# Keys' weights loaded with the columns, the first split of x shared by two engines, another bank for the first sum, GpSimd making low weights, and new instruction orders

## The edit

The columns (gains, null key and others) are loaded in the same rows as layer 0's keys' weights, by one transfer instead of two; the small network's input is loaded behind the first two query groups. The high parts of the first pair's x are made half on ScalarE and half on VectorE. The first sum of keys and values goes to `bank_p` in place of `bank_t`, and waits for x's low parts only behind its first four passes. GpSimd in place of VectorE makes the low parts of query group 0 (two halves). There are 8 instead of 17 idle transposes, and the network's position product stands behind the first query product. Many calls change places on all engines.

```diff
-        cols_sb = sb("cols_sb", [P, COLUMNS])
+        cols_sb = raw[:, KC * QKV:KC * QKV + COLUMNS]
...
+        def keys_values_of(s):
+            return (bank_p if s == 0 else bank_t)[:, 0:2 * P]
...
# SyncE
             load_x(1)
-            load_columns()
-            sp.dma_start(net_in_sb, net_in).then_inc(net_in_loaded, 16)
-            load_wkv(0)
+            load_keys_and_columns()
             load_wq(0, 0)
             load_wq(0, 1)
+            sp.dma_start(net_in_sb, net_in).then_inc(net_in_loaded, 16)
...
# GpSimd
+            def first_query_weights(k):
+                cols, raw_cols = parts_of(0, 0)[k]
+                pool.wait_ge(w_h_ready, parts_split(0, 0, k + 1))
+                pool.tensor_tensor(wq_l[:, :, cols], raw_group(0)[:, :, raw_cols], wq_h[:, :, cols].bitcast(F32), ALU.subtract)\
+                    .then_inc(first_w_ready, 1)
...
             first_key_weights()
-            pads()
+            first_query_weights(0)
+            first_query_weights(1)
             causal_bias0(0)
             masked_bias(0, 0)
             net_deviation(MV1, VE1)
             causal_bias0(1)
-            null_norm()
             masked_bias(0, 1)
             masked_bias(0, 2)
+            null_norm()
             normalise(0, 0)
...
# ScalarE: split_first_x
-                for c in range(KC):
+                for c in range(KC // 2):
                     act.activation(xt_h[:, 0, c, :], first_x(c), ACT.Copy, scale=g_in_sb[:, 0, c:c + 1])\
                         .then_inc(xt_h_ready, 2)
...
# VectorE: split_first_x
+                dve.wait_ge(xt_psum, 2)
+                dve.wait_ge(wkv_loaded[0], 16)
+                for c in range(KC // 2, KC):
+                    dve.tensor_scalar(xt_h[:, 0, c, :], first_x(c), g_in_sb[:, 0, c:c + 1], None, ALU.mult).then_inc(xt_h_ready, 2)
+                dve.wait_ge(xt_h_ready, 2 * KC)
                 for c in range(KC):
-                    dve.wait_ge(xt_h_ready, KC * (1 + 2 * c // KC))
...
             x_stats(1)
-            halve_gains()
             first_null()
             x_normalise(0)
             x_normalise(1)
             split_first_x()
-            weights(0, 0)
+            clear()
             weights(0, 1)
-            clear()
+            net_first()
             take_mask(0)
+            halve_gains()
             null_key(0)
-            net_first()
             weights(0, 2)
...
# TensorE: project_first_keys_values
-                to = bank_t[:, 0:2 * P]
+                to = keys_values_of(0)
                 pe.wait_ge(w_h_ready, 1)
-                pe.wait_ge(xt_ready, 1)
                 pe.wait_ge(xt_h_ready, 2 * KC)
                 for c in range(KC):
                     pe.matmul(to, wh[c], xh[c], start=c == 0, stop=False)
+                pe.wait_ge(xt_ready, 1)
                 for c in range(KC // 2):
                     pe.matmul(to, wh[c], xl[c], start=False, stop=False)
...
             transpose_x(1)
-            idle(17)
+            idle(8)
             project_first_keys_values()
+            project_queries(0, 0, 0)
             net_positions()
-            project_queries(0, 0, 0)
             project_queries(0, 0, 1)
...
             project_queries(0, 3, 1)
+            transpose_keys_values(0)
+            scores(0, 1)
             transpose_p(0, 0)
-            scores(0, 1)
             transpose_x(2)
```

More of the change, by code:

```diff
@@ L103, in queries_split @@
 def queries_split(layer, g, parts):
-    return parts_split(layer, g, parts) - layer - 1
+    return parts_split(layer, g, parts) - layer - 1 - halves_of(0, 0)
 def parts_split(layer, g, parts):
@@ L121, in flat, with build @@
     return v.rearrange("(a n) -> a n", a=1)
-def build(nc, x, bias0, columns, rows, masks, wq, wkv, wo, g_out, net_in, w1, b1, w2, out):
+def build(nc, x, bias0, keys_columns, rows, masks, wq, wkv, wo, g_out, net_in, w1, b1, w2, out):
     table = nc.dram_tensor("bias_table", (H, HALF, TABLE_WIDTH), F32, kind="Internal").ap()
@@ L402, in load_wq, with load_keys_and_columns, load_last_wkv @@
                     .then_inc(wq_loaded[layer][g], 16)
-            def load_wkv(layer):
-                sp.dma_start(raw_group(KEYS), wkv[layer].rearrange("p (c n) -> p c n", c=KC))\
-                    .then_inc(wkv_loaded[layer], 16)
+            def load_keys_and_columns():
+                sp.dma_start(raw[:, KC * INNER:KC * QKV + COLUMNS], keys_columns).then_inc(wkv_loaded[0], 16)
+            def load_last_wkv():
+                sp.dma_start(raw_group(KEYS), wkv.rearrange("p (c n) -> p c n", c=KC)).then_inc(wkv_loaded[1], 16)
             def load_wo(layer, half):
@@ L619, in _ @@
             constants()
+            pads()
             x_deviation(0)
@@ L646, in _ @@
             normalise(1, 1)
+            masked_bias(2, 2)
             normalise(1, 2)
             normalise(1, 3)
-            masked_bias(2, 2)
             masked_bias(2, 3)
             normalise(2, 0)
+            normalise(2, 1)
             masked_bias(3, 0)
+            normalise(2, 2)
             masked_bias(3, 1)
-            normalise(2, 1)
             y_deviation(0)
-            normalise(2, 2)
+            masked_bias(3, 2)
+            x_deviation(4)
             normalise(2, 3)
-            x_deviation(4)
             normalise(3, 0)
-            masked_bias(3, 2)
             y_deviation(1)
+            x_deviation(5)
             normalise(3, 1)
-            x_deviation(5)
             masked_bias(3, 3)
-            y_deviation(2)
             normalise(3, 2)
             normalise(3, 3)
+            y_deviation(2)
+            x_deviation(6)
+            masked_bias(4, 0)
+            masked_bias(4, 1)
             key_norms(2)
-            masked_bias(4, 0)
-            x_deviation(6)
             y_deviation(3)
             x_deviation(7)
-            masked_bias(4, 1)
             query_norms(2, 0, 0)
             query_norms(2, 0, 1)
+            masked_bias(4, 2)
             query_norms(2, 1, 0)
-            masked_bias(4, 2)
             normalise(4, 0)
             masked_bias(4, 3)
+            normalise(4, 1)
             masked_bias(5, 0)
-            normalise(4, 1)
             normalise(4, 2)
+            key_norms(3)
             masked_bias(5, 1)
+            query_norms(2, 1, 1)
             masked_bias(5, 2)
-            key_norms(3)
-            query_norms(2, 1, 1)
             normalise(4, 3)
@@ L692, in _ @@
             query_norms(3, 0, 0)
+            query_norms(3, 0, 1)
+            normalise(5, 2)
             masked_bias(6, 1)
-            normalise(5, 2)
+            normalise(5, 3)
             masked_bias(6, 2)
-            query_norms(3, 0, 1)
-            normalise(5, 3)
+            query_norms(3, 1, 0)
             normalise(6, 0)
             masked_bias(6, 3)
+            normalise(6, 1)
             masked_bias(7, 0)
-            query_norms(3, 1, 0)
-            normalise(6, 1)
             normalise(6, 2)
@@ L706, in _ @@
             normalise(6, 3)
+            normalise(7, 0)
             y_deviation(4)
             query_norms(3, 1, 1)
-            normalise(7, 0)
+            masked_bias(7, 3)
             normalise(7, 1)
-            masked_bias(7, 3)
+            normalise(7, 2)
             y_deviation(5)
-            normalise(7, 2)
             normalise(7, 3)
@@ L866, in _ @@
             weights(0, 3)
+            copy_keys_values(0)
+            copy_queries(0, 1)
             copy_keys(0)
-            copy_queries(0, 1)
-            copy_keys_values(0)
             net_tanh(0, TP1, bank_o)
@@ L875, in _ @@
             split_x(2)
+            exps(0, 2)
             copy_p(0, 0)
-            exps(0, 2)
             copy_p(0, 1)
             split_x(3)
+            output_weights(0, 0)
             exps(0, 3)
-            output_weights(0, 0)
             output_weights(0, 2)
+            exps(1, 0)
+            copy_p(0, 2)
             copy_queries(1, 0)
-            copy_p(0, 2)
-            exps(1, 0)
+            split_o(0, 0)
             exps(1, 1)
-            split_o(0, 0)
+            copy_keys(1)
+            net_tanh(1, TP2, bank_y)
+            copy_p(0, 3)
+            copy_queries(1, 1)
+            split_o(0, 1)
             copy_keys_values(1)
-            copy_keys(1)
-            copy_p(0, 3)
-            net_tanh(1, TP2, bank_y)
             exps(1, 2)
-            copy_queries(1, 1)
             copy_p(1, 0)
+            exps(1, 3)
             copy_queries(1, 2)
@@ L908, in _ @@
             copy_p(1, 3)
+            weights(1, 1)
             exps(2, 2)
-            weights(1, 1)
             copy_p(2, 0)
@@ L914, in _ @@
             split_o(1, 1)
-            copy_p(2, 2)
             exps(3, 0)
             split_o(2, 0)
+            copy_p(2, 2)
+            weights(1, 2)
             copy_p(2, 3)
             exps(3, 1)
-            split_o(2, 1)
             copy_p(3, 0)
             split_x(4)
+            split_o(2, 1)
+            exps(3, 2)
             copy_p(3, 1)
             split_x(5)
```

(255 more changed lines are left out.)

69 lines of the change are left out of this document (29 added, 40 removed).

## The program it belongs to

```python
# layer 0 (layer 1: bias from a network, q and k normalised, softmax of q k * 8 + bias)
xn = layernorm(x, g_in)                       # x: (32, 128, 512)
q = (xn @ Wq).reshape(b, n, H, DH) * scale    # H = 16 heads, DH = 64
k, v = split(xn @ Wkv)                        # one head of keys and values
sim = q @ k.T + bias                          # a null key in front; causal, padding masked
out = softmax(sim) @ v
x = x + layernorm(out @ Wo, g_out)
```

## The kernel as it stood

| What | Value |
|---|---|
| Time, median of 3 runs | 177.33 us (177.24 to 177.77) |
| Profiled execution, its own time | 177.81 us |
| Span of the profiled core (slowest of 8) | 176.0 us |
| Spans of the 8 cores | 174.4 to 176.0 us |
| TensorE busy (PE) | 167.2 us, 95% |
| VectorE busy (DVE) | 127.0 us, 72% |
| ScalarE busy (ACT) | 117.6 us, 67% |
| GpSimd busy (POOL) | 104.5 us, 59% |
| Chain that ended last, by engine | PE 89%, DVE 5%, DMA 3% |
| PE busy in the stretch from 14.35 to 28.00 us | 13.65 of 13.65 us |

### Its profile

The page is one execution under the profiler, slowest core; times in us unless marked ns, Lnnn a source line. Parts: engine busy times, 40 slices in busy tenths (PEclk is TensorE's granted clock), DMA queues, the critical chain, the costliest instruction groups (busy, mean ns, idle before and its releaser), DMA issues.

```text
span 176.0 us, 4079 instructions; the slowest of 8 cores (174.4 to 176.0 us)
## 1 busy us (share of the span) xinstructions
PE 167.2 (95%) x1227; PEld 138.7 (79%) x1227; DVE 127.0 (72%) x461; ACT 117.6 (67%) x407; POOL 104.5 (59%) x188
## 2 busy tenths in 40 slices
PE   6799998999999999999999998999999999999980
PEld 6698997589979778777897895999967677677780
DVE  1568887979338589886793695569878997693474
ACT  3182665898799795854984186398999765978200
POOL 1527995666661975672235023795999989884011
PEclk9999999999999999999999999999999999999998
DMA  5999991000599836820000006000000000010111
GB/s 84 267 290 325 322 337 51 6 0 0 169 247 356 146 46 123 221 89 4 0 2 0 0 4 236 6 4 0 0 4 2 0 2 4 0 60 4 60 60 61
DMA packets 8137, 15.79 MB, mean 90 GB/s; under 512 B 1970, under 2 KB 4658, under 8 KB 7476
## 3 DMA queue, kind: packets, MB, share of 16 engines
q1 hardware_dynamic: 7972, 15.47, 30.5%
q10 hardware_dynamic: 144, 0.07, 0.1%
HBM read 13.70 MB, written 1.84 MB: 88 GB/s over the span
## 4 chain that ended last, share of the span: by engine, by line
PE 89%; DVE 5%; DMA 3%; issue 1%; DVEq 0%; ACT 0%; SPq 0%
PE bank_q L1519 23%; PE bank_y L1717 23%; PE bank_s L1672 9%; PE bank_p L1682 7%; PE bank_o L1701 5%; PE bank_o L1697 4%; PE bank_q L1730 3%; DMA x_all<-in_x 3%; PE bank_y L1519 3%; PE bank_t L1519 2%; PE bank_t L1565 2%; PE bank_p L1527 1%; PE bank_q L1598 1%; DVE x_moments_sb L1135 1%; DVE xt_l L1154 1%
## 5 line engine op out<-in xcount | busy, mean ns | idle before, releaser
L832 ACT ACTIVATE p_raw<-s_sb,neg_m 128x66 f32<-128x66 f32 (+1 forms) x128 | 46.6, 374 | 3.8 <-DVE neg_m L1248 3.4
L1519 PE MATMUL bank_q<-xt_h,wq_h 128*128 128x256 f32 x128 | 37.2, 291 | 0.0
L1519 PE MATMUL bank_q<-xt_h,wq_l 128*128 128x256 f32 x128 | 36.1, 282 | 0.0
L1519 PE MATMUL bank_q<-xt_l,wq_h 128*128 128x256 f32 x128 | 36.0, 281 | 0.0
L568 POOL TENSOR_TENSOR p_sb<-p_raw,rden 128x256 f32<-128x256 f32 x32 | 20.7, 648 | 19.7 <-DVE rden L1255 19.2
L559 POOL TENSOR_TENSOR bias_g<-bias,mask_row 128x260 f32<-128x260 f32 x32 | 22.4, 699 | 5.1 <-DVE neg_m L1239 3.6
L832 ACT ACTIVATION_READ_ACCUMULATOR p_raw<-s_sb,neg_m 128x1 f32 x128 | 25.2, 197 | 0.0
L1519 PEld LDWEIGHTS bank_q<-xt_h,wq_h 128*128 128x128 f32 x128 | 24.0, 188 | 0.8 <-issue 0.8
L1717 PE MATMUL bank_y<-wo_h,ot_h 128*128 128x512 f32 x56 | 24.4, 436 | 0.1
L1519 PEld LDWEIGHTS bank_q<-xt_l,wq_h 128*128 128x128 f32 x128 | 24.3, 190 | 0.0
L1519 PEld LDWEIGHTS bank_q<-xt_h,wq_l 128*128 128x128 f32 x128 | 24.0, 188 | 0.0
(11 more groups left out here) (148 smaller groups left out, 380.7 us busy)
## 6 DMA issues: line engine op xcount, KB each, us to landing
raw<-in_wq SPq DMA_DIRECT2D x8, 512.0 KB, 10.7
wo_raw<-in_wo SPq DMA_DIRECT2D x4, 1024.0 KB, 6.9
x_all<-in_x SPq DMA_DIRECT2D x4, 256.0 KB, 9.2
w_sb<-in_w SPq DMA_DIRECT2D x1, 1024.0 KB, 13.7
bias<-in_bias SPq DMA_DIRECT2D x2, 392.0 KB, 10.0
bias_table<-net SPq DMA_DIRECT2D x1, 768.0 KB, 11.3
out_x<-x_all SPq DMA_DIRECT2D x3, 256.0 KB, 2.0
raw<-in_wkv SPq DMA_DIRECT2D x2, 256.0 KB, 4.9
```

Source lines behind the costliest of these rows:

```text
L832: last = act.activation(p_raw[:, g % 2, lo:hi], s_sb[:, g % 2, lo:hi], ACT.Exp, bias=neg_m[:, h:h + 1], scale=-1.0 if layer_of(n) == 0 els ...
L1519: last = pe.matmul(to, a, b, start=(k == 0), stop=(k == len(passes) - 1))
```

## A guess before measuring

TensorE, busy 167.2 of 176.0 us, sets the end, so only an earlier start helps: query products 1.0 us earlier plus 0.13 for the halving, 177.33 - 1.1 = 176.2 us, between 175.2 and 177.5 (0.66 faster, 0.19 same, 0.15 slower).

## Timing with the edit

Change in run time: +1.0%.

The changed kernel takes 179.47 us (median of 5 runs, 178.94 to 179.76), and the kernel before beside it 177.33 us: a ratio of 1.0103 (95% interval 1.0072 to 1.0134), 1.0% slower. The forecast was 176.2 us. The ratios here leave out the few slow executions (more than 1.5% above the fastest of their kernel) and are not the quotients of the medians, from which they differ by up to 0.0024.

The account below looks back on a forecast made before the run.

Parts of the forecast that it names:

- The step that failed: At the start: eight idle transposes end near 10.5 us with x's data there by then; halving taken off VectorE adds 0.13.
- the keys' sum: At the start, on TensorE: it should end near 12.1 us, not 13.3.
- the query products: Behind the keys' sum, moved position product counted: their stream stands at 13.35 us instead of 14.35, 1.0 us earlier.
- Eight idle transposes: At TensorE's start: they take 2.59 x 8 / 17 = 1.2 us and end near 10.5 us.
- The new orders: In the middle and at the end: they move calls that mostly have slack already, worth about nothing.
- Two high parts of x: At the start: ScalarE makes two in 0.84 us, VectorE two beside it; all four stand at about 10.2, not 10.9.
- the two low halves: GpSimd's new work for the query weights: 1.40 us per subtraction, 2.8 us in all, first low weights about 12.3 us.
- the first softmax part: On GpSimd: ready at 27.46 us before, now asked for behind the next scores near 28.5, so GpSimd's new work fits.
- The way named for a slower end: First layer: later GpSimd and exchanged calls leave TensorE waiting some 1.7 us, ending at 177.9 us; chance of slower 0.15.
- GpSimd's wait of 1.12 us for the mask row: On GpSimd: this earlier wait takes most of its 2.8 us of new work.
- the gain in the start: Start up to the query products: 1.0 us earlier, plus 0.13 us from the halving of the gains.

## Review

### Why the prediction was wrong

The forecast was 176.2 us, 1.1 us less than before; the kernel took 179.47 us, 2.1 us more.

**The main cause is the merged load.** The columns, needed early and in small amount, now arrive with the keys' weights. VectorE's null-key product waits for them and stands ahead of the normalisation of x, so that x waits too: the statistics were done at 5.3 to 6.1 us on the eight cores, and normalisation began at 6.2 to 7.5 (on the median core at 6.9, in the kernel before at 6.0). With that product alone moved behind the normalisations, the ratio to the kernel before fell from 1.0103 to 1.0031; with the merged load alone put into the kernel before, that kernel became 1.5% slower (there it also made VectorE's second normalisation and GpSimd's first subtraction collide, on all eight cores).

**The step that failed** is the one that took x's transposes to come when they came before, or 0.13 us earlier for the halving of the gains taken off VectorE's path. The forecast gave the merged load no term. On the slowest core of each profile the first normalisation began at 7.53 us where it had begun at 6.70, and the transposes of x ended at 10.10 us where they had ended at 9.27. Everything reckoned from there came out late: the keys' sum was to end near 12.1 and ended at 13.32, and the query products, position product included, were to stand at 13.35 and stood at 14.37.

**The clock was left out.** TensorE's granted clock has two levels, and at the start of a kernel which of them holds differs from core to core. Eight idle transposes were to take 1.2 us, 8/17 of the 2.59 us of all 17. But on the slowest core of the kernel before, from which this was worked out, the first seven of the 17 began 0.21 us apart and the other ten 0.11; eight at the slower pace are 1.7 us, at the faster 0.9. On the slowest core of the changed kernel they took 1.46 us, 0.26 more than forecast, with most of them at 0.21. There the slower pace came from the wait: TensorE's clock had been at the upper level from 4.3 us, TensorE then idled for 2.86 us, and from 8 to 10 us the granted clock was 0.50. Four of the eight cores fell in this way, in the profile of the kernel before none. With the wait kept and eight more idle transposes ahead of it, no core's clock fell, and the ratio was 1.0041. The Trainium skill, in "TensorE: Matmul & The Clock Gate", section "What's actually happening", says that the clock is gated by how busy the array has lately been and that activity releases it; the traces agree, with 0.50 after the idle stretch and no fall where TensorE was kept busy.

**The new orders were not worth nothing.** They were forecast as neutral. With all new parts but the old orders behind the start, TensorE's stream went from 157.43 us back to 156.82 on the median core, and the ratio to 1.0068; with the null-key product later in both kernels, the old orders took the ratio from 1.0031 to 0.9963. (The stream is what runs from the query products to TensorE's last matmul.) No single wait carries these 0.6 us: the longest one that TensorE has for another engine behind the start, for a copy of queries, is 0.7 us where it was 0.6. On the slowest cores 0.4 us of it have come by the first scores of the second layer (95.21 us behind the start of the query products, in the kernel before 94.83). What it consists of stays open. What follows the last matmul grew by 0.26 us on the median core. There the finish of the item before the last moved behind the first statistics of the last one and began at 170.70 us, in the kernel before at 169.18, so its store leaves later. With the old orders the end was 0.11 us shorter, so the new orders are at most a part of the reason; the rest stays open.

**What held.** Two high parts of x took 0.84 us on ScalarE, as read, and the other two 0.88 us beside it on VectorE. GpSimd made the two low halves in 2.54 us where 2.8 were reckoned, and TensorE did not wait for the first softmax part: it was ready at 28.08 us, and the second scores ran on TensorE until 29.70. The way named for a slower end, TensorE waiting for GpSimd and the softmax parts, is not what happened. Yet one reason given for this was weak: GpSimd's wait of 1.12 us for the mask row, said to take most of its 2.8 us of new work, is less than half of it. The larger room was its wait of 3.28 us for the bias, until 12.40 us; in the changed kernel it made low halves until 14.16 us, and the first softmax part came 0.62 us later than before. With the null-key product later and the old orders, the start of the median core was 12.19 us against 12.73 before, and the kernel took 0.9963 of the time (0.9926 to 1.0001, so not quite clear of no change): the gain in the start exists, but on a typical core it is 0.5 us and not 1.0, which was worked out from the slowest core alone, one of two that were at the slower pace until past 10 us.

### What to carry to other kernels

When two loads are merged, everything that waited for the smaller one waits for the larger, and in a queue of instructions that runs in order the first such wait also holds whatever stands behind it: list those waits before counting the transfer saved. A pause ahead of TensorE's first real work costs more than its length where the clock falls in it. A start that is read from the slowest core alone holds for that core's clock: read another core too. And one event that releases VectorE and GpSimd together can make them collide where they had been apart.

### What the runs showed of the hardware that was not expected

The profile's granted clock reads 1.00 ahead of its first record, whatever the pace. On all eight cores of all seven profiles the first transposes begin 0.21 us apart, and the faster pace (0.11 us for these) comes with the first record, at 4.3 to 14.4 us. In six of the seven profiles the slowest core is one that was at the slower pace at 10 us; in the seventh, with 28 idle transposes ahead of x, no core was.

A normalisation of 128x512 on VectorE takes 0.55 us alone and 1.48 to 1.72 us when GpSimd's 128x512 subtraction (1.26 us) begins just ahead of it or within 0.05 us; when VectorE's starts 0.11 to 0.13 us earlier, it takes 0.54 us and GpSimd's takes 1.55. The later one seems to wait out the other rather than share with it. The Trainium skill says this in "SBUF — State Buffer", section "SBUF: two separate sides": the two engines share a pair of ports under an exclusive lock, and of two operations that need it the one that starts first keeps it for the whole instruction. The numbers agree with that, but for the pairs in which VectorE started up to 0.05 us earlier and was still the one to wait (7.53 and 7.58 us on one core with the merged load alone).
